# Masked attention scores in 32x32 instead of 32x64 TensorE tiles, on one Trainium2 core

## The diff under test

The scores of f < 2 take the form that those of f = 2 have: output tiles of 32 columns, four of them (b) for each row group, so that each half of the 64 queries has its own mask product, and no second, accumulating one. A stage has 16 mask products of 32x32 instead of 16 of 32x64, and 16 score products of 32x32 instead of 8 of 32x64; all move 256 columns as before. The spread matrix becomes 32 wide and the constants 96 columns narrower. The list of stages is untouched.

```diff
-C_IDENT, C_HEAD, C_SPREAD, C_CAUSAL, C_DIST, C_CARRY = 0, 128, 132, 260, 356, 452
+C_IDENT, C_HEAD, C_SPREAD, C_CAUSAL, C_DIST, C_CARRY = 0, 128, 132, 164, 260, 356
-        spread = sb("spread", [2, SEQ], BF16)
+        spread = sb("spread", [LOW], BF16)
...
                     if f < 2:
-                        for h in range(2):
-                            for r in range(ROWS):
-                                row = slice(32 * r, 32 * r + 32)
-                                for s in range(2):
-                                    mm(s_ps[64 * s:64 * s + 64, r, 0:QH * SEQ]
-                                       .rearrange("p (j k) -> p j k", k=SEQ), spread[row, h, :],
+                        for r in range(ROWS):
+                            row = slice(32 * r, 32 * r + 32)
+                            for s in range(2):
+                                for h in range(2):
+                                    at = 64 * s + LOW * h
+                                    mm(s_ps[at:at + LOW, r, 0:QH * SEQ]
+                                       .rearrange("p (j k) -> p j k", k=SEQ), spread[row, :],
                                        bias[f][row, h, 2 * p + s, None, :].broadcast_to([32, QH, SEQ]),
-                                       start=h == 0, stop=False)
+                                       start=True, stop=False)
...
                     if f < 2:
                         for r in range(ROWS):
-                            for s in range(2):
-                                t0 = (2 * p + s) * SEQ
-                                last = mm(s_ps[64 * s:64 * s + 64, r, 0:QH * SEQ]
+                            for b in range(4):
+                                t0 = (2 * p + b // 2) * SEQ
+                                last = mm(s_ps[32 * b:32 * b + 32, r, 0:QH * SEQ]
                                           .rearrange("p (j k) -> p j k", k=SEQ),
-                                          qT[f][32 * r:32 * r + 32, t0:t0 + SEQ],
+                                          qT[f][32 * r:32 * r + 32, t0 + LOW * (b % 2):t0 + LOW * (b % 2) + LOW],
                                           km[f][32 * r:32 * r + 32, :, t0:t0 + SEQ], start=False, stop=True)
...
-    for h in range(2):
-        consts[part, C_SPREAD + SEQ * h + LOW * h + low] = 1.0
+    consts[part, C_SPREAD + low] = 1.0
```

More of the change, by code:

```diff
@@ L500, in _ @@
                                 mm(s_ps[32 * b:32 * b + 32, r, 0:QH * WIDTH[k]]
-                                   .rearrange("p (j k) -> p j k", k=WIDTH[k]), spread[row, 0, 0:32],
+                                   .rearrange("p (j k) -> p j k", k=WIDTH[k]), spread[row, :],
                                    causal16[row, None, both[k]].broadcast_to([32, QH, WIDTH[k]]),
@@ L746, in _ @@
             dve.wait_ge(const_loaded, 16)
-            v.tensor_copy(spread[:, :, :].rearrange("p a b -> p (a b)"),
-                          const[:, C_SPREAD:C_SPREAD + 2 * SEQ]).then_inc(setup_dve, 1)
+            v.tensor_copy(spread[:, :], const[:, C_SPREAD:C_SPREAD + LOW]).then_inc(setup_dve, 1)
             v.tensor_copy(causal16[:, :], const[:, C_CAUSAL:C_CAUSAL + LOW + SEQ]).then_inc(setup_dve, 1)
```

## The computation

```python
# x, ctx: (128, 64, 128) float32, 16 heads of 8; masks: (128, 1, 64, 64) bool
def _mha(xq, xkv, Wq, bq, Wk, bk, Wv, bv, Wo, bo, mask, h):      # f = 0 (self), f = 1 (cross)
    ...
    scores = jnp.einsum('bhqd,bhkd->bhqk', q, k) / jnp.sqrt(jnp.float32(dk))
    scores = jnp.where(mask, scores, jnp.float32(-1000000000.0))
    prob = jax.nn.softmax(scores, axis=-1)
    out = jnp.einsum('bhqk,bhkd->bhqd', prob, v)
    ...
    return out @ Wo + bo
x = tgt + _mha(tgt, tgt, ..., tgt_mask, H)
x = x + _mha(x, encoder_out, ..., src_tgt_mask, H)
x = x + (jax.nn.relu(x @ W1.T + b1) @ W2.T + b2)
# then the second layer (f = 2): causal scores, softmax, cumulative sum, exp(-sqrt(distance)), softmax,
# output projection, layer norm, feed-forward, layer norm
```

## Baseline

| | |
|---|---|
| measured, median of 3 | 1247.29 us (1241.07 to 1249.92) |
| the profiled execution, its own time | 1250.48 us |
| its span in the profile | 1248.7 us, 53555 instructions |
| TensorE matmul busy | 1035.8 us (83%), 23584 matmuls |
| TensorE weight load busy (overlaps the matmuls) | 623.3 us (50%) |
| VectorE | 845.1 us (68%) |
| ScalarE | 775.9 us (62%) |
| GpSimd | 608.6 us (49%) |
| mean granted TensorE clock | 0.941 |

### Its profile

The page is one execution under the profiler, slowest core; times in us unless marked ns, Lnnn a source line. Parts: engine busy times, 40 slices in busy tenths (PEclk is TensorE's granted clock), DMA queues, the critical chain, the costliest instruction groups (busy, mean ns, idle before and its releaser), DMA issues. The chain is left out here.

```text
span 1248.7 us, 53555 instructions
## 1 busy us (share of the span) xinstructions
PE 1035.8 (83%) x23584; PEld 623.3 (50%) x23584; DVE 845.1 (68%) x1436; ACT 775.9 (62%) x1219; POOL 608.6 (49%) x504
## 2 busy tenths in 40 slices
PE   5796778879898988989898898988889898877664
PEld 3453545545554555555554555555555555544332
DVE  3454767767876868777676777777777777776552
ACT  3345565856757667666666667675767667664651
POOL 4025352653646454545555454454735556454750
PEclk9897999999999989989899999999999999999777
DMA  4100000000000001000000000000010000000000
GB/s 146 35 13 7 3 24 11 15 25 2 16 24 15 25 3 37 2 15 24 15 24 15 24 2 29 11 16 24 24 29 3 20 15 4 2 12 3 10 5 14
DMA packets 18899, 23.15 MB, mean 19 GB/s; under 512 B 1648, under 2 KB 14320, under 8 KB 18544
## 3 DMA queue, kind: packets, MB, share of 16 engines
q1 hardware_dynamic: 18672, 19.74, 5.2%
HBM read 15.54 MB, written 4.19 MB: 16 GB/s over the span
## 5 line engine op out<-in xcount | busy, mean ns | idle before, releaser
L728 ACT ACTIVATE pt<-t_ps 128x512 f32<-128x512 f32 x352 | 193.5, 594 | 100.0 <-PE t_ps L535 98.8
L951 POOL TENSOR_SCALAR km<-kx,const 128x512 f32<-128x512 f32 x192 | 130.6, 699 | 206.9 <-PE s_ps L520 112.4
L535 PE MATMUL t_ps<-const,ss 128*128 128x128 f32 x1408 | 203.8, 288 | 26.9 <-issue 13.0
L771 DVE TENSOR_REDUCE mx<-s_ps 128x16 f32<-128x1024 f32 x128 | 155.9, 1218 | 97.3 <-PE s_ps L512 95.3
L535 PEld LDWEIGHTS t_ps<-const,ss 128*128 128x128 f32 x1408 | 163.9, 147 | 90.0 <-issue 87.2
L914 POOL TENSOR_TENSOR ex<-sm,mxa 128x512 f32<-128x512 f32 x64 | 96.0, 1500 | 208.5 <-DVE mxa L796 208.0
L930 POOL TENSOR_TENSOR ex<-ex,distg 128x512 f32<-128x512 f32 x64 | 111.5, 1743 | 127.4 <-DVE rtot L806 127.3
L558 PEld LDWEIGHTS m_ps<-vb,pt 128*32 128x32 f32 x10240 | 112.3, 113 | 119.3 <-issue 118.8
L558 PE MATMUL m_ps<-vb,pt 128*32 128x18 f32 x10240 | 127.9, 189 | 49.1 <-issue 27.2
L779 DVE TENSOR_TENSOR ss<-s_ps,mx 128x1024 f32<-128x1024 f32 x128 | 155.6, 1215 | 8.3
L940 POOL TENSOR_TENSOR ss<-te,mxb 128x512 f32<-128x512 f32 x64 | 116.6, 1822 | 59.7 <-DVE mxb L817 47.8
(11 more groups left out here) (86 smaller groups left out, 1620.5 us busy)
## 6 DMA issues: line engine op xcount, KB each, us to landing
cT<-ctx_in SPq DMA_DIRECT2D x16, 256.0 KB, 2.9
xA<-x SPq DMA_DIRECT2D x16, 256.0 KB, 2.9
mask_in<-mask SPq DMA_DIRECT2D x32, 128.0 KB, 2.7
out<-yo SPq DMA_DIRECT2D x16, 256.0 KB, 3.0
W<-weights SPq DMA_DIRECT2D x1, 1536.0 KB, 8.8
const<-consts SPq DMA_DIRECT2D x1, 832.0 KB, 10.0
W<-weights SPq DMA_DIRECT2D x1, 192.0 KB, 2.5
const<-consts SPq DMA_DIRECT2D x1, 178.0 KB, 3.8
```

What stands on the lines that cost most here:

```text
L535: last = tr(t_ps[:, q, j * P:(j + 1) * P], ss[t % SS][:, c:c + P], ident)
L728: A(pt[t % PT][:, 4 * q:4 * q + 4, :], t_ps[:, q, :].rearrange("p (m t) -> p m t", m=4), ACT.Exp).then_inc(probs_ready, 2 if short else 1)
L771: v.tensor_reduce(out=mx[:, f, :].rearrange("p (r j) -> p r j", r=ROWS), in_=heads(s_ps[:, :, 0:QH * SEQ]), op=ALU.max, axis=AX.X).then_in ...
L951: last = g_.tensor_scalar(km[f][:, j, :], kx[f][:, :], head_rows[:, j:j + 1], 1.0, ALU.mult, ALU.mult)
```

## Timing with the edit

Slower: a run takes 3.1% more time than it did.

The changed kernel takes 1285.06 us (median of 4 runs, 1279.64 to 1287.51) against 1246.13 us (1241.07 to 1249.92): ratio 1.0309, 95% interval 1.0258 to 1.036, 38.9 us slower. The two profiled executions are 1284.22 and 1250.48 us, 33.7 us apart. The granted clock is the same in both, 0.939 and 0.941.

A forecast was written before the change was run, and what follows sets the result against it. TensorE was taken to bound the kernel: +0.18 us for each of 128 stages, +23 us, less about a quarter for idle time, nothing added for issue idle, gave about +18 us: 1265 us, range 1250 to 1281 us.

The forecast's parts named there:

- the direction: Whole kernel: slower after the change, with a chance of 0.73 for slower by over 1%.
- The price of a stage: TensorE's path, each of 128 masked stages: 0.78 us becomes 0.96 us, net +0.18 us, +23 us in all.
- The two parts of that sum: TensorE, each masked stage: second mask round saved, 0.12 us; scores go from 16 to 32 instructions and lose 0.30 us.
- The way to a gain: TensorE's masked stages: longer scores hide behind waits, masks keep 0.12 us; 15 us less, about 1232 us; over 1% faster: 0.05.
- The discount: TensorE's masked stages: about a quarter taken off the +23 us for stages that fall into TensorE's idle time.
- The issue idle: TensorE idle with no wait shown: may grow with 2048 more matmuls and as many weight loads; nothing certain added.

The follow-up runs named there:

- second trace of the kernel before: The kernel before with 32 empty TensorE instructions behind the scores of each masked stage, which never reached the program: 1254.48 us, ratio 1.0011.

## Afterwards

### Why the direction was right and the size too small

**The measured cause.** The change costs 38.9 us by two things. The first is TensorE's hold of each stage with a mask, from its first product to the first matmul of the next stage: 0.787 us before and 0.963 us after, and 128 times 0.176 is about 23 us. The second, the other 16 us (10 to 22 by the interval of the ratio), goes with idle time in which TensorE waits for its own instructions. Idle time that the trace puts down to "issue" rose from 84.0 to 97.5 us, and the gaps at the start of a new block of 256 instructions from 56.2 us in 57 gaps to 76.0 us in 71, where a second trace of the kernel before has 59.6 us in 59. The stage now puts 96 matmuls and weight loads into 0.96 us where it had 64 in 0.79 us, and blocks of 256 that are worked off in under 3.3 us went from 42 to 54, most of them followed by such a gap. A kernel made for this bears it out: with 16 products of 8 columns added to each such stage of the kernel before, which hold TensorE for 15 us in all, it became 28 us slower, with 80.2 us of gaps at block starts. Fewer products need not help: with the changed scores but no masks at all, each stage was held 0.14 us less than before, 18 us in all, the program had as many instructions as before, and the kernel was only 2 us faster, with 65.7 us of such gaps.

**The price of a stage: right as a sum.** The prediction took the new form's 0.96 us from the stages of the third attention that already had it, set it against 0.78 us, and got +0.18 us and +23 us. The trace after has 0.963 us. The second round of masks saved its 0.12 us, and the scores took 0.84 us in place of 0.54, as read.

**The two parts of that sum: wrong when taken apart.** The prediction priced the masks at -0.12 us and the scores at +0.30 us, as if each could be had alone. With the masks alone in 32x32 tiles and the scores in 32x64, the hold rose by 0.09 us and the kernel was 6.5 us slower (ratio 1.0052, 1.0022 to 1.0082), not 15 us faster. With the scores alone it rose by 0.23 us and the kernel was 46 us slower. Together the two halves would be +0.32 us, and the whole change is +0.18 us. Against its own price the new form of the masks came out 0.21 us dearer when the scores kept the old one, as they then start 0.26 us behind the masks in place of 0.12 us and take 0.62 us in place of 0.54 us; the new form of the scores came out 0.07 us cheaper behind masks in the old one, as they start 0.11 us later and take 0.66 us in place of 0.84 us. The Trainium skill, TensorEngine Tiling (Array Packing), section "Key Properties", says that a change of tiling mode, not merely of tile, drains TensorE. The later start of the scores behind masks in the other form agrees with that, in both mixtures; the drain itself is not seen in these traces.

Nor is the 0.30 us a price of 32 score instructions as such: with the masks left out the same 32 held TensorE for 0.646 us. Behind masks of the same form only eight score products start at once, and the rest follow from about 0.2 us later on. Turning their order, so that neighbours lie in different row groups, left the hold at 0.964 us. What holds the other eight back is not settled.

**The way to a gain: did not come.** The prediction's other side, that the masks keep 0.12 us while the longer scores hide behind waits, needed TensorE's slack to take up the scores. VectorE's maximum, which needs the last score, waited 95.3 us for them before and 121.3 us after, 26 us more, so they did not hide.

**The discount: not borne out.** The prediction took off a quarter, 5 us, for stages that fall into idle time of TensorE. The measured increase is above the full 23 us, and TensorE's busy time alone rose by 27.1 us. Its waits for other engines did fall, by 6 to 8 us in the profiled pair, but with the scores alone in the new form they did not (113.5 us before, 114.3 us there), so no share of the longer stages can be called hidden.

**The issue idle: the step that failed most.** The prediction named it, wrote that it may grow with 2048 more matmuls and as many weight loads, and added nothing. What the change cost beyond the hold is 16 us, and the trace shows 13.5 us more issue idle (10.4 us against the second trace of the kernel before). That is why the time, 1285 us, lies above the range to 1281 us, 39 us from before where 18 us were forecast. The trace before shows the cause, though not the size. Packets of TensorE's code have 256 instructions and never start less than 3.30 us apart in any trace of this study, so one instruction in 12.9 ns is the fastest arrival seen; the stage before drew one in 12.3 ns, and the form it was to take, 96 in 0.96 us, draws one in 10.0 ns. Of TensorE's idle gaps over 0.15 us, 57 ended 1.1 to 1.6 us after such a packet had landed before, and 73 after. An estimate from the trace before alone, 16 more packets at its 57 gaps of about 1 us in 190 packets, would have added 5 us; the rest goes with the denser stages of the new form. The Trainium skill, Runtime: NRT & Kernel Launch, section "Instruction fetch mechanics", says that code is refilled in blocks of 16 KiB, 256 instructions, which agrees with the packets here. It calls the cost of crossing such a block mostly hidden; in this kernel it is not, with 56.2 us of gaps at block starts before and 76.0 us after, and the measurement decides.

**What stays open.** That these gaps are waits for code rests on where they lie in the code, on when they end after a packet's landing, and on the kernel with the short products added; the filling of TensorE's instruction memory was not seen directly. In the kernel without masks, 10 of the 16 us beyond the hold are issue idle and 6 us are longer waits for other engines, but why it has 64 gaps at block starts, with hardly more fast blocks than before, is not shown. In the profiled pair of the change, which is 33.7 us apart, busy time rose by 27.1 us and idle time between matmuls by 7.5 us; the busy time grew by 4.6 us more than 128 times the hold, which was not traced further.

### What to carry to other kernels

Price a run of small matmuls in a new tile form as a whole, by a stage of the same kernel that already has that form and what stands ahead of it; a saved round and a longer one can't be added up from separate rows when the form changes between them. Then count instructions, weight loads too, against the time they get: where a long straight program already shows "issue" idle, look whether its gaps lie at the start of a packet's worth of instructions, and how long TensorE works on such a block of 256. Blocks of under 3.3 us were mostly followed by a gap of about 1 us here, and a change that makes more of them is to be charged for it. A shorter hold with the same number of instructions bought 2 us of 18 here.

### What was not expected of the hardware

- TensorE's code came in packets of 16384 bytes for 256 instructions, at no less than 3.30 us from start to start, and 57 to 77 gaps in each trace, of about 1 us each, lay at the first instructions of such a block. The kernels whose masked stages drew one instruction in 9.4 to 10.6 ns had 10 to 18 us more issue idle than the kernel before (7 to 15 us against its second trace), one of them with no more code.
- Sixteen float32 score products of 32x32 took 0.646 us by themselves, and 0.66 us when they came behind masks of 32x64, but 0.84 us behind masks of 32x32. In the first two cases all sixteen first passes started within 0.12 us, in the third only eight did; why is not settled.
- Two halves of a change can both lose and cost less together than their sum: the hold rose by 0.09 and 0.23 us with one half each, and by 0.18 us with both (6.5 and 46 us of time, and 39 us).
